# The first normalisation moved from VectorE to ScalarE, with the step tables rewritten

## The chip, the cores and the metric

One Trainium2 chip, all eight cores, each with its own sequence; nothing is exchanged between them. The metric is the device time of the slowest core in microseconds. In the profile PE is TensorE, DVE VectorE, ACT ScalarE, POOL GpSimd and SP SyncE.

## The reference, cut to what matters

Each core takes one sequence of 1024 tokens of width 128 through a Mamba-like layer, a layer norm, a routed feed-forward part (FFN) and two more layer norms:

```
h   = layernorm(x) * norm_w + norm_b
x_, z = split(h @ in_proj.T)
x_  = silu(causal_conv4(x_) + conv_b)
dt, B, C = split(x_ @ x_proj.T)
dt  = softplus(dt @ dt_proj.T + dt_b)
state[t] = exp(dt[t] * A) * state[t-1] + dt[t] * x_[t] * B[t]
y   = sum_n(state * C) + x_ * D
x1  = layernorm(x + (y * silu(z) @ out_proj.T + x))
m   = mix(x1)                        # three neighbouring tokens
hid = m @ W1[p] + b1[p]              # 9 paths of width 32
p*  = argmax(tanh(m @ Wo1 + bo1) @ Wo2 + bo2)
f   = layernorm(x1 + hid[p*] @ W2[p*] + b2[p*]) * gamma + beta
out = layernorm(x1 + f)
```

The change concerns the line `x1 = layernorm(...)`, that is `(v - mean) * rstd` over 128 channels.

## The kernel before, in words

The 1024 tokens are cut into five chunks of 156, 248, 248, 248 and 124. A chunk has 8 scan units, each 128 partitions by four segments of the chunk's length, so there are 40 units, numbered 0 to 39; chunk c holds units 8c to 8c+7. For a unit, ACT makes the decays exp(dt*A) (L884, four instructions in two halves), DVE or POOL makes the product with B (L1217 on DVE for two units of four, L1048 on POOL for the others), DVE runs the scan (L1234), POOL multiplies the states by C (`times_c`, L1069), and PE sums over the states into PSUM (`sum_states`, L588). `save_states` (L1060, POOL) carries the last states of four units to the next chunk; it waits for the scan of the fourth. A scan needs its decays; `times_c` needs its scan; decays of unit s+1 need the scan of unit s-1.

Around this scan run the other steps. For each chunk c: project, convolve and softplus for a later chunk (DVE: L1157 and L1160, `softplus_small`; POOL: L1076 and L1081, `softplus_sum`), and behind the chunk the gate (L1242), the output projection (L602, L606), the statistics of the first layer norm (DVE: L1251, L1255), the inverse root (ACT: `inverse_root`, L893, L895), the normalisation `norm1` (DVE: L1262, one instruction for each token tile, source in PSUM), the transpose of x1 (L615), its copy (L903), and the FFN of the group: `mix` (L625), HB with the scores (L633, L658), HA (L633, L927), `choose` on DVE (L1274 to L1282), `masks` (L682), `keep_chosen` (L1291) and the second product (L708). POOL adds beta to x1 (`x1b`, L1129) and scales w1 once (`w1m`, L1123, three instructions).

Every engine runs one list in order. Each list is written out by a loop over half steps q (q = 2s is the even half step of unit s, q = 2s+1 the odd one). A step stands at `before(c, NAME)` or `past(c, NAME)`, where numbers come from tables: PAST for groups 0 to 2, NEAR for group 3, LAST for group 4. A step of one engine may have to wait for another at any place; whatever stands behind it on its engine then waits too. PSUM banks for the small matrix steps are shared out by the table BANK; the jobs of a bank follow each other, and PE waits until the job before was read out.

The output projection groups hold 1, 2, 2, 2 and 1 token tiles; groups 2 and 3 take four rows more (`x1e`), so `norm1` has 1, 2, 3, 3 and 1 instructions.

Of the kernel before, what the change touches and what calls it, by code (L numbers as in the profile page):

```python
# [57 lines left out]

BEFORE = dict(TRANSPOSE=-24, PROJ_XA=-21, PROJ_XB=-21, SILU=-19, PROJ_DBL=-18, PROJ_DT=-17, SOFT=-15, POOL_SOFT=-12,
              PROJ_Z=-13, PROJ_B=-7)  # L60
PAST = dict(X1B=10, GATE0=-5, GATE1=2, OUT0=2, OUT=2, STAT1=5, ROOT1=5, NORM1=6, X1T=7, MIX=8, HB=11, HA=14,
            HA_ACT=14, SCORES=13, CHOOSE=15, CHOICE=15, CHOICE8=15, KEEP=18, DVE_KEEP=18, SECOND0=21, SECOND=23,
            STAT2=24, ROOT2=24, NORM2=26, ROOT3=34, NORM3=36, OUT3=37)

NEAR = dict(X1B=7, GATE0=-6, GATE1=2, OUT0=2, OUT=2, STAT1=4, ROOT1=3, NORM1=5, X1T=7, MIX=10, HB=11, HA=12,
            HA_ACT=14, SCORES=13, CHOOSE=13, CHOICE=15, CHOICE8=15, KEEP=17, DVE_KEEP=17, SECOND0=20, SECOND=22,
            STAT2=23, ROOT2=23, NORM2=24, ROOT3=31, NORM3=30, OUT3=39)
LAST = dict(X1B=7, GATE0=-7, GATE1=1, OUT0=3, OUT=5, STAT1=3, ROOT1=0, NORM1=5, X1T=6, TABLE=10, HB=14, HA=19,
            HA_ACT=21, SCORES=15, CHOOSE=13, CHOICE=21, CHOICE8=28, KEEP=22, DVE_KEEP=16, SECOND0=14, SECOND=31,
            STAT2=21, ROOT2=32, NORM2=27, ROOT3=33, NORM3=28, OUT3=29)  # L70
# [17 lines left out]
def past(c, name):  # L88
    return 2 * W * (c + 1) + (PAST, NEAR, LAST)[max(0, c - NC + 3)][name]
# [75 lines left out]
def build(nc, x_in, head_in, convw_in, mid_in, tail_in, out):  # L165
# [6 lines left out]
    with ExitStack() as ctx:  # L172
        def sb(name, shape, dt=f32):
            return ctx.enter_context(nc.sbuf_tensor(name, shape, dt))
# [4 lines left out]
        def sem(name):  # L179
            return ctx.enter_context(nc.semaphore(name))  # L180
# [608 lines left out]
        def _(act):  # L789
# [99 lines left out]
            def inverse_root(i, group):  # L889
# [96 lines left out]
            for q in range(2 * STEPS):  # L986
# [146 lines left out]
        def _(dve):  # L1133
# [13 lines left out]
            def root_ready(i, group):  # L1147
                dve.wait_ge(rs_ready[i], LN_GROUPS[i].index(group) + 1)
# [319 lines left out]
```

## Time and profile before

| what | us |
|---|---|
| median of 3 runs | 197.19 (195.91 to 197.92) |
| the profiled execution, its own time | 195.24 |
| its span, first to last instruction, slowest core (7) | 193.5 |
| spans of the eight cores | 189.7 to 193.5 |
| busy on core 7: PE, DVE, ACT, POOL | 140.4, 146.3, 129.2, 128.2 |

The 1.7 us between the profiled time and the span lie around the program. Rows are of core 7 unless they say otherwise. Times in timelines count from the start of that core's span. An instruction's idle time before it stands in brackets with what ended it.

### The profile page before, as it was taken

What the parts mean: (1) busy time and instruction counts of PE and PEld (TensorE: products, weight loads), DVE (VectorE), ACT (ScalarE), POOL (GpSimd) and SP (SyncE); (2) the same over time, 40 slices, a digit from 0 to 9 for tenths busy, and PEclk for the clock granted to TensorE, in tenths of its full rate; (3) what the DMA queues carried; (4) which work ended last, traced back from release to release, by engine and by line L of the source; (5) the groups of instructions that cost most, each with busy time, mean ns of one, the idle gap of its engine ahead of it and who ended that gap; (6) DMA issues with size and microseconds to landing.
All of it is one profiled execution on the core that took longest, in us unless ns stands there. A gap on an engine that the chain in (4) does not pass through costs nothing.

```text
span 193.5 us, 2649 instructions; the slowest of 8 cores (189.7 to 193.5 us)
## 1 busy us (share of the span) xinstructions
PE 140.4 (73%) x778; PEld 89.6 (46%) x778; DVE 146.3 (76%) x245; ACT 129.2 (67%) x310; POOL 128.2 (66%) x103
## 2 busy tenths in 40 slices
PE   7885848789557579535656956799778797858970
PEld 2375735348325147224233742476362475437840
DVE  5456953891799999799997669979987689974513
ACT  4446954984894778890947999155793948954832
POOL 0178132696698999996999999495989549420000
PEclk9999965557955858995795885579965799988555
DMA  4915340779773892063793003164000000000100
GB/s 77 283 72 132 85 86 10 177 197 190 179 162 99 218 209 53 7 146 90 190 225 90 0 3 105 44 123 101 0 0 0 3 0 27 2 3 2 41 27 14
DMA packets 10000, 16.80 MB, mean 87 GB/s; under 512 B 2561, under 2 KB 7297, under 8 KB 9986
## 3 DMA queue, kind: packets, MB, share of 16 engines
q1 hardware_dynamic: 9986, 16.63, 36.0%
q8 instruction: 6, 0.10, 0.2%
q14 instruction: 8, 0.07, 0.2%
HBM read 14.03 MB, written 2.59 MB: 86 GB/s over the span
## 4 chain that ended last, share of the span: by engine, by line
PE 30%; POOL 22%; ACT 16%; issue 13%; DVE 9%; DMA 7%; SPq 2%; POOLq 0%; DVEq 0%; ACTq 0%
POOL yc L1069 11%; POOL st L1048 6%; PE by_bank L588 3%; ACT dec L884 3%; DVE st L1234 3%; PE bank L606 3%; DMA du_rep<-du_rows 2%; PE bank L633 2%; PE bank L498 2%; ACT L967 2%; ACT L954 2%; PE dec L557 2%; POOL dtv L1076 2%; PE bank L625 2%; DMA bc_rep<-bc_rows 2%
## 5 line engine op out<-in xcount | busy, mean ns | idle before, releaser
L1069 POOL TENSOR_TENSOR yc<-st,bc_rep 128x992 f32<-128x992 f32 (+2 forms) x39 | 70.1, 1808 | 22.1 <-DVE st L1234 22.1
L1234 DVE TENSOR_TENSOR_SCAN st<-dec,st 128x996 f32<-128x996 f32 (+2 forms) x40 | 73.6, 1856 | 12.6 <-ACT dec L884 12.5
L884 ACT ACTIVATE dec<-dt_rep,head 128x248 f32<-128x248 f32 (+2 forms) x156 | 58.7, 421 | 6.3 <-DVE st L1234 6.2
L1048 POOL TENSOR_TENSOR st<-du_rep,bc_rep 128x992 f32<-128x992 f32 (+2 forms) x18 | 35.5, 1974 | 2.9 <-DMA du_rep<-du_rows 2.9
L588 PE MATMUL by_bank<-yc,mid 128*32 128x248 f32 (+2 forms) x320 | 27.0, 430 | 7.0 <-POOL yc L1069 6.8
L1217 DVE TENSOR_TENSOR st<-du_rep,by_bank 128x992 f32<-128x992 f32 (+2 forms) x18 | 18.1, 1008 | 5.2 <-DMA du_rep<-du_rows 5.2
L498 PE MATMUL bank<-ht,wcx 128*128 128x248 f32 (+2 forms) x80 | 20.9, 433 | 0.7 <-ACT ht L797 0.7
L498 PEld LDWEIGHTS bank<-ht,wcx 128*128 128x128 f32 x80 | 17.9, 263 | 4.6 <-issue 2.0
L588 PEld LDWEIGHTS by_bank<-yc,mid 128*32 128x32 f32 x320 | 8.6, 124 | 18.0 <-POOL yc L1069 11.5
L606 PE MATMUL bank<-tail,zs 128*128 128x128 f32 (+1 forms) x36 | 8.7, 378 | 7.9 <-DVE zs L1242 7.9
L893 ACT ACTIVATE rs<-mv,eps 128x2 f32<-128x2 f32 (+2 forms) x14 | 4.1, 292 | 12.8 <-DVE mv L1255 7.3
L573 PE MATMUL by_bank<-xd,mid 32*128 32x248 f32 (+2 forms) x20 | 7.1, 495 | 6.7 <-DVE st L1206 3.2
L1157 DVE SCALAR_TENSOR_TENSOR sp_t<-sp_t,sp_y 128x496 f32<-128x496 f32 (+1 forms) x4 | 10.3, 2582 | 2.2 <-ACT sp_t L848 2.0
L822 ACT ACTIVATE zs<-bank 128x496 f32<-128x496 f32 (+1 forms) x4 | 2.1, 527 | 13.7 <-PE bank L524 13.7
L606 PEld LDWEIGHTS bank<-tail,zs 128*128 128x128 f32 (+1 forms) x36 | 6.0, 228 | 10.3 <-DVE zs L1242 8.4
L633 PE MATMUL bank<-xm,tail 128*128 128x256 f32 (+3 forms) x18 | 8.1, 560 | 2.1 <-ACT u L810 0.8
L954 ACT ACT_TABLE_LOAD x7 | 9.0, 1283 | 0.1
L967 ACT ACT_TABLE_LOAD x7 | 9.0, 1283 | 0.1
L573 PEld LDWEIGHTS by_bank<-xd,mid 32*128 32x128 f32 x20 | 4.5, 265 | 8.8 <-issue 7.3
L524 PE MATMUL bank<-ht,head 128*128 128x248 f32 (+2 forms) x20 | 7.5, 523 | 1.3 <-ACT dtv L850 1.3
L551 PE MATMUL bank<-xd,mid 97*128 97x248 f32 (+1 forms) x16 | 5.4, 474 | 4.2 <-ACT xd L833 4.2
L585 PE MATMUL by_bank<-u,diag_d 128*128 128x248 f32 (+2 forms) x20 | 6.8, 430 | 1.0 <-DVE zs L1242 1.0
(178 smaller groups left out, 243.1 us busy)
## 6 DMA issues: line engine op xcount, KB each, us to landing
bc_rep<-bc_rows SPq DMA_DIRECT2D x12, 248.0 KB, 4.7
dt_rep<-dt_rows SPq DMA_DIRECT2D x24, 124.0 KB, 3.6
du_rep<-du_rows SPq DMA_DIRECT2D x24, 124.0 KB, 4.0
tail<-in_tail SPq DMA_DIRECT2D x1, 800.0 KB, 9.0
dt_rows<-dtv SPq DMA_DIRECT2D x6, 124.0 KB, 1.9
du_rows<-duv SPq DMA_DIRECT2D x6, 124.0 KB, 1.9
bc_rep<-bc_rows SPq DMA_DIRECT2D x4, 156.0 KB, 3.3
bc_rep<-bc_rows SPq DMA_DIRECT2D x4, 124.0 KB, 2.6
```

Of the source, the lines that this page charges most:

```text
L498: last = mm(cols, wcx[:, i, k * P:(k + 1) * P], ht[:, START[c] + i:START[c + 1] + i], start=i == 0, stop=i == DC - 1)
L573: last = mm(b_bank[:, i * CH[c]:(i + 1) * CH[c]], bsel[DR:DR + 2 * DS, i, :], xd[DR:DR + 2 * DS, c % 2, 0:CH[c]], start=True, stop=True)
L588: last = mm(y_bank[DW * j:DW * j + DW, 0:CH[c]], ssum[:, :], products_of(s)[:, j, :], start=False, stop=n == NG - 1)
L606: last = mm(cols[0:rows, i, :], g[:, k, t * P:t * P + rows], wo[:, k, :], start=False, stop=k == BLK - 1 and i == 0)
L633: return mm(dst, w1[:, cols], mixed_of(c), start=True, stop=True)
L884: last = activate(cols[:, j, 1:], times[:, j, :], ACT.Exp, scale=a_cols[:, J * k + j, n:n + 1])
L954: table("silu_and_others")
L967: table("natural_log_exp_and_others")
L1048: tt(segments(s)[:, :, 1:], replicas(du_rep, c)[:, :, k, :], bc_of(c)[:, 0, n, :].unsqueeze(1).broadcast_to([P, J, CH[c]]), ALU.mult).then ...
L1069: tt(products_of(s), segments(s)[:, :, 1:], bc_of(c)[:, 1, n, :].unsqueeze(1).broadcast_to([P, J, CH[c]]), ALU.mult).then_inc(cmul_done, 1)
L1217: tt(segments(s)[:, :, 1:], replicas(du_rep, c)[:, :, k, :], b_bank[:, i * CH[c]:(i + 1) * CH[c]].unsqueeze(1).broadcast_to([P, J, CH[c]]) ...
L1234: nc.vector.tensor_tensor_scan(states, dec[s % 2][:, 0:size], states, 0.0, ALU.mult, ALU.add).then_inc(scan_done, 1)
```

## The change

`norm1` of groups 0 to 3 now has two parts. DVE makes a bias, nb1 = -mean * rstd, one column for each tile, in one SCALAR_TENSOR_TENSOR with both tensors, mv and rs, in SBUF. ACT then makes x1 = rstd * v + nb1 in one ACTIVATE for each tile, and it, not DVE, frees the PSUM bank of the projection. Group 4 stays on DVE.

The tables are rewritten: some steps move by one to four half steps, `w1m` on POOL goes from half step 40 to 45, and some bank jobs change place. Of the tables one pair of lines stands here, the rest of the diff in full:

```diff
-            STAT2=24, ROOT2=24, NORM2=26, ROOT3=34, NORM3=36, OUT3=37)
+            STAT2=24, ROOT2=24, NORM2=26, ROOT3=34, NORM3=35, OUT3=38, NORM1_ACT=6)
...
-LASTBANK = dict(out=5, HB=5, HA0=5, scores=3, choice=6, MA0=2, MB=5, Y=4)
-BANK = dict(transpose=1, x=0, dbl=1, dt=0, z=0, out=1, x1t=1, mix=1, HB=1, HA0=0, HA1=0, scores=1, choice=1, MA0=1,
-            MA1=0, MB=0, Y=0)
+LASTBANK = dict(out=5, HB=3, HA0=5, scores=6, choice=6, MA0=2, MB=5, Y=4)
+BANK = dict(transpose=0, x=0, dbl=1, dt=0, z=0, out=1, x1t=1, mix=1, HB=1, HA0=0, HA1=1, scores=1, choice=1, MA0=1,
+            MA1=1, MB=0, Y=0)
...
-MIXW = 40
+MIXW = 45
...
+        nb1 = sb("nb1", [P, TILES])
...
+        nb1_ready = sem("nb1_ready")
...
+            def norm1(c):
+                act.wait_ge(nb1_ready, c + 1)
+                src = bank_of("out", c)[:, :].rearrange("p (i m) -> p i m", m=DM)
+                for i, (t, rows, dst) in enumerate(out_rows(c)):
+                    last = activate(dst, src[0:rows, i, :], ACT.Identity, scale=rs[1][0:rows, 0, t:t + 1],
+                                    bias=nb1[0:rows, t:t + 1])
+                last.then_inc(free_sem("out", c), 1)
...
+                    if c < NC - 1 and q == past(c, "NORM1_ACT"):
+                        norm1(c)
...
             def norm1(c):
                 root_ready(1, OUT_ALL[c])
+                if c < NC - 1:
+                    a, b = OUT_ALL[c]
+                    stt(nb1[:, a:b], mv[1][:, a:b, 0], -1.0, rs[1][:, 0, a:b], ALU.mult, ALU.mult
+                        ).then_inc(nb1_ready, 1)
+                    return
                 src = out_source(c)
```

DVE at the first normalisation of group 1, before and with the change. L1217 (L1229) is the product for unit 20, the first L1234 (L1246) behind it the scan of unit 19:

```order
L1255 BN_AGGR mv<-bn 128x2 x2
L1217 TENSOR_TENSOR st<-du_rep,by_bank 128x4x248
L1262 TENSOR_SCALAR x<-bank,mv,rs 128x128 x2
L1234 SCALAR_TENSOR_TENSOR st<-dec,st 128x996
L1217 TENSOR_TENSOR st<-du_rep,by_bank 128x4x248
```

```order
L1267 BN_AGGR mv<-bn 128x2 x2
L1229 TENSOR_TENSOR st<-du_rep,by_bank 128x4x248
L1274 SCALAR_TENSOR_TENSOR nb<-mv,rs 128x2
L1246 SCALAR_TENSOR_TENSOR st<-dec,st 128x996
L1229 TENSOR_TENSOR st<-du_rep,by_bank 128x4x248
```

Two instructions that read PSUM have become one that reads two tensors of SBUF, in the same place ahead of the same scan. Group 0 reads the same, with units 12 and 11 and one tile.

POOL in the same stretch, from the softplus of chunk 3 on. L1069 (L1081) are `times_c` of units 17 and 18, then 19, 20 and so on; L1060 (L1072) is `save_states` behind unit 19:

```order
L1081 TENSOR_TENSOR duv<-dtv,u 128x496
L1069 TENSOR_TENSOR yc<-st,bc_rep 128x992 x2
L1048 TENSOR_TENSOR st<-du_rep,bc_rep 128x4x248
L1123 TENSOR_SCALAR w1m<-tail,head 128x320 x3
L1060 COPY st<-st 128x16
L1069 TENSOR_TENSOR yc<-st,bc_rep 128x992
L1048 TENSOR_TENSOR st<-du_rep,bc_rep 128x4x248
L1069 TENSOR_TENSOR yc<-st,bc_rep 128x992 x3
```

```order
L1093 TENSOR_TENSOR duv<-dtv,u 128x496
L1081 TENSOR_TENSOR yc<-st,bc_rep 128x992 x2
L1060 TENSOR_TENSOR st<-du_rep,bc_rep 128x4x248
L1072 COPY st<-st 128x16
L1081 TENSOR_TENSOR yc<-st,bc_rep 128x992
L1060 TENSOR_TENSOR st<-du_rep,bc_rep 128x4x248
L1081 TENSOR_TENSOR yc<-st,bc_rep 128x992 x2
L1135 TENSOR_SCALAR w1m<-tail,head 128x320 x3
L1081 TENSOR_TENSOR yc<-st,bc_rep 128x992
```

The three `w1m` instructions have left the place ahead of `save_states` and stand behind `times_c` of unit 21.

ACT in the tail, behind the FFN of group 3. The `rs` pairs are inverse roots: 128x1 is that of `norm1` of group 4, 128x3 that of the last norm of group 2, whose normalisation is the x3 row:

```order
L940 ACTIVATE hid<-bank 9x256
L893 ACTIVATE rs<-mv,eps 128x1
L895 ACTIVATE rs<-rs 128x1
L893 ACTIVATE rs<-mv,eps 128x3
L895 ACTIVATE rs<-rs 128x3
L816 ACTIVATE hn<-xt,nb,rs 128x128 x3
L903 ACTIVATE x1t<-bank 128x128
```

```order
L950 ACTIVATE hid<-bank 9x256
L895 ACTIVATE rs<-mv,eps 128x3
L897 ACTIVATE rs<-rs 128x3
L895 ACTIVATE rs<-mv,eps 128x1
L897 ACTIVATE rs<-rs 128x1
L818 ACTIVATE hn<-xt,nb,rs 128x128 x3
L913 ACTIVATE x1t<-bank 128x128
```

The two pairs have changed places.

## Rows read from the trace of the kernel before

**Rows 1.** The page, the chain that ended last, by line.
```profile
POOL yc L1069 11%; POOL st L1048 6%; PE by_bank L588 3%; ACT dec L884 3%; DVE st L1234 3%; PE bank L606 3%; DMA du_rep<-du_rows 2%; PE bank L633 2%; PE bank L498 2%; ACT L967 2%; ACT L954 2%; PE dec L557 2%; POOL dtv L1076 2%; PE bank L625 2%; DMA bc_rep<-bc_rows 2%
```

**Rows 2.** Windows of core 7: length; busy PE, PEld, DVE, ACT, POOL; clock.
```profile
61.50:87.50 26.00, 17.18 (x108) 9.58 (x106) 24.47 (x16) 21.52 (x48) 25.99 (x15) 0.83 0.53 128
90.20:120.60 30.40, 21.52 (x129) 12.26 (x127) 25.61 (x25) 23.99 (x54) 30.30 (x18) 0.72 0.41 102
121.00:137.00 16.00, 14.89 (x83) 9.78 (x84) 14.59 (x23) 6.27 (x19) 11.28 (x8) 0.77 0.40 81
```

**Rows 3.** Timeline of POOL, 60 to 102 us: start us, length us.
```profile
61.57 4.21 POOL L1069 TENSOR_TENSOR yc<-st,bc_rep 128x992 f32<-128x992 f32 x2
65.71 2.31 POOL L1048 TENSOR_TENSOR st<-du_rep,bc_rep 128x992 f32<-128x992 f32 x1
67.94 0.24 POOL L1060 COPY st<-st 128x16 f32<-128x16 f32 x1
...
91.47 4.19 POOL L1069 TENSOR_TENSOR yc<-st,bc_rep 128x992 f32<-128x992 f32 x2
95.61 2.30 POOL L1048 TENSOR_TENSOR st<-du_rep,bc_rep 128x992 f32<-128x992 f32 x1
97.89 3.20 POOL L1123 TENSOR_SCALAR w1m<-tail,head 128x320 f32<-128x320 f32 x3
```

**Rows 4.** Timeline of DVE at the first two normalisations.
```profile
64.92 0.40 DVE L1262 TENSOR_SCALAR x<-bank,mv,rs 128x128 f32<-128x128 f32 x1
...
95.12 0.72 DVE L1262 TENSOR_SCALAR x<-bank,mv,rs 128x128 f32<-128x128 f32 x2
...
95.76 2.22 DVE L1234 TENSOR_TENSOR_SCAN st<-dec,st 128x996 f32<-128x996 f32 x1
```

**Rows 5.** Timelines of DVE and POOL around softplus.
```profile
83.28 4.73 DVE L1157 SCALAR_TENSOR_TENSOR sp_t<-sp_t,sp_y 128x496 f32<-128x496 f32 x1
...
117.97 2.87 DVE L1157 SCALAR_TENSOR_TENSOR sp_t<-sp_t,sp_y 128x248 f32<-128x248 f32 x1
...
83.10 2.32 POOL L1048 TENSOR_TENSOR st<-du_rep,bc_rep 128x992 f32<-128x992 f32 x1
...
85.36 2.13 POOL L1069 TENSOR_TENSOR yc<-st,bc_rep 128x992 f32<-128x992 f32 x1
...
88.95 1.24 POOL L1076 TENSOR_TENSOR dtv<-dtv,sp_t 128x496 f32<-128x496 f32 x1 [1.46 <-DVE sp_t L1160]
```

**Rows 6.** Timeline of DVE on core 2, the same softplus step.
```profile
114.55 1.02 DVE L1157 SCALAR_TENSOR_TENSOR sp_t<-sp_t,sp_y 128x248 f32<-128x248 f32 x1
```

**Rows 7.** Forms of one line: count, shortest/median/longest ns, first and last start.
```profile
L1197 DVE SCALAR_TENSOR_TENSOR nb<-mv,rs x3: 122/161/164, 155.7 to 183.5; 128x2 f32<-128x2 f32 x2, 128x3 f32<-128x3 f32 x1
...
L1262 DVE TENSOR_SCALAR x<-bank,mv,rs x7: 374/401/410, 64.9 to 158.9; 128x128 f32<-128x128 f32 x7
...
L816 ACT ACTIVATE hn<-xt,nb,rs x7: 479/481/494, 159.2 to 186.1; 128x128 f32<-128x128 f32 x7
```

**Rows 8.** Timelines of DVE and POOL at the third normalisation.
```profile
130.37 0.73 DVE L1262 TENSOR_SCALAR x<-bank,mv,rs 128x128 f32<-128x128 f32 x2 [1.16 <-ACT rs L895]
...
133.61 0.21 POOL L1060 COPY st<-st 128x16 f32<-128x16 f32 x1 [2.23 <-DVE st L1234]
```

**Rows 9.** Timelines of PE and DVE in the FFN of group 2.
```profile
148.11 1.65 PE L633 MATMUL bank<-xm,tail 128*128 128x384 f32 x2 [0.67 <-ACT hid L927]
...
152.34 1.02 DVE L1291 TENSOR_TENSOR hid<-hid,bank 128x384 f32<-128x384 f32 x2
```

**Rows 10.** Timelines of ACT and DVE in the tail.
```profile
176.35 0.29 ACT L893 ACTIVATE rs<-mv,eps 128x1 f32<-128x1 f32 x1 [4.34 <-DVE mv L1255]
...
176.79 0.28 ACT L893 ACTIVATE rs<-mv,eps 128x3 f32<-128x3 f32 x1
...
178.83 0.28 ACT L903 ACTIVATE x1t<-bank 128x128 f32<-128x128 f32 x1
...
177.34 0.16 DVE L1197 SCALAR_TENSOR_TENSOR nb<-mv,rs 128x3 f32<-128x3 f32 x1 [1.02 <-ACT rs L895]
```

More of the change, by code:

```diff
@@ L60 @@
               PROJ_Z=-13, PROJ_B=-7)
-PAST = dict(X1B=10, GATE0=-5, GATE1=2, OUT0=2, OUT=2, STAT1=5, ROOT1=5, NORM1=6, X1T=7, MIX=8, HB=11, HA=14,
-            HA_ACT=14, SCORES=13, CHOOSE=15, CHOICE=15, CHOICE8=15, KEEP=18, DVE_KEEP=18, SECOND0=21, SECOND=23,
-            STAT2=24, ROOT2=24, NORM2=26, ROOT3=34, NORM3=36, OUT3=37)
-NEAR = dict(X1B=7, GATE0=-6, GATE1=2, OUT0=2, OUT=2, STAT1=4, ROOT1=3, NORM1=5, X1T=7, MIX=10, HB=11, HA=12,
-            HA_ACT=14, SCORES=13, CHOOSE=13, CHOICE=15, CHOICE8=15, KEEP=17, DVE_KEEP=17, SECOND0=20, SECOND=22,
-            STAT2=23, ROOT2=23, NORM2=24, ROOT3=31, NORM3=30, OUT3=39)
@@ L68 @@
-LAST = dict(X1B=7, GATE0=-7, GATE1=1, OUT0=3, OUT=5, STAT1=3, ROOT1=0, NORM1=5, X1T=6, TABLE=10, HB=14, HA=19,
-            HA_ACT=21, SCORES=15, CHOOSE=13, CHOICE=21, CHOICE8=28, KEEP=22, DVE_KEEP=16, SECOND0=14, SECOND=31,
-            STAT2=21, ROOT2=32, NORM2=27, ROOT3=33, NORM3=28, OUT3=29)
+PAST = dict(X1B=7, GATE0=-5, GATE1=2, OUT0=2, OUT=2, STAT1=5, ROOT1=5, NORM1=6, X1T=7, MIX=9, HB=11, HA=14,
+            HA_ACT=14, SCORES=12, CHOOSE=14, CHOICE=15, CHOICE8=15, KEEP=16, DVE_KEEP=18, SECOND0=20, SECOND=23,
+            STAT2=24, ROOT2=24, NORM2=26, ROOT3=34, NORM3=35, OUT3=38, NORM1_ACT=6)
@@ new lines @@
+NEAR = dict(X1B=7, GATE0=-6, GATE1=2, OUT0=2, OUT=2, STAT1=4, ROOT1=4, NORM1=5, X1T=7, MIX=10, HB=11, HA=12,
+            HA_ACT=14, SCORES=13, CHOOSE=13, CHOICE=15, CHOICE8=15, KEEP=16, DVE_KEEP=16, SECOND0=20, SECOND=22,
+            STAT2=23, ROOT2=25, NORM2=24, ROOT3=32, NORM3=29, OUT3=45, NORM1_ACT=5)
+LAST = dict(X1B=10, GATE0=-7, GATE1=1, OUT0=3, OUT=5, STAT1=2, ROOT1=4, NORM1=5, X1T=6, TABLE=11, HB=15, HA=18,
+            HA_ACT=22, SCORES=17, CHOOSE=11, CHOICE=21, CHOICE8=29, KEEP=22, DVE_KEEP=14, SECOND0=12, SECOND=31,
+            STAT2=17, ROOT2=31, NORM2=25, ROOT3=35, NORM3=33, OUT3=30)
```

## The prediction

> **What bounds the kernel now.** I read the chain that ended last, then the windows, then the timelines of POOL and DVE. Among the chain's lines POOL's `times_c` leads with 11% of the span [rows 1]. The windows say where: from 61.5 to 87.5 us POOL is busy 25.99 of 26.00, from 90.2 to 120.6 us 30.30 of 30.40, and DVE in these two 24.47 and 25.61 [rows 2]. So for 56 us POOL has no gap, and DVE runs just ahead of it with 1.5 and 4.8 us to spare. From 121 to 137 us the picture turns: POOL has 11.28 of 16.00 and PE 14.89 [rows 2]; here the projection and the FFN of group 1 on PE carry the chain. The tail, around and behind 176 us, is one serial chain through DVE, ACT and PE [rows 10].
>
> The normalisations to be moved lie at 64.92 (group 0), 95.12 (group 1), 130.37 (group 2) and near 158.6 us (group 3), all on DVE directly ahead of a scan [rows 4, 7, 8].
>
> **The work taken from DVE.** Nine of L1262's instructions and two for the four extra rows leave DVE, about 0.4 us each when alone [rows 7], 0.32 us in a row (0.72 for two) [rows 4]: 0.3, 0.6, 1.0 and 1.0 us by group, 2.9 us in all. In groups 0 and 1 DVE isn't the engine without gaps, so this alone gives nothing there. What comes in its place, the bias, is short when POOL is idle: its twin L1197 took 0.12 to 0.16 us [rows 7].
>
> **The bias against POOL.** This is the term that decides. L1262 reads PSUM and started while `times_c` ran (61.57 + 4.21 = 65.78) [rows 3]; it took its normal 0.40 us [rows 4]. The bias reads mv and rs, both in SBUF. The nearest rows for a DVE instruction with two SBUF tensors while POOL runs are those of L1157. At 83.28 us it was issued under POOL's product (83.10 + 2.32) and took 4.73 us, to 88.01: it let the product end, let `times_c` run as well (85.36 + 2.13 = 87.49), and only then ran. POOL's gap of 1.46 us before 88.95 is just L1157 and L1160 running one after the other. At 117.97 us the same cost 2.87 us [rows 5]. All L1197 instructions of before ran with POOL idle, so the trace shows no short one under a running POOL. The bounds are 0.1 us (it isn't held up) and the whole wait to the next gap of POOL; I take the wait, since L1157 is the row of the same kind, two SBUF tensors in a SCALAR_TENSOR_TENSOR.
>
> How long the wait is depends on who goes first when POOL ends one instruction and has the next one ready. Over the eight cores the softplus step gives 18 such meetings; POOL's next went first in 15 (the two in [rows 5] among them), DVE in 3 (one of them took 1.02 us [rows 6]). I take POOL.
>
> The Trainium skill, page SBUF — State Buffer, section Who interferes with whom, has the rule that a VectorE instruction with two SBUF inputs contends with a GpSimd instruction that reads SBUF and that the second to issue is blocked until the first finishes. The 4.73 us row agrees that it is blocked, and shows a longer block than to the end of one instruction. If the bias were held only to the end of the first, groups 0 and 1 would cost some 0.1 us each and not 2.2; that is the rival "short wait" below.
>
> Group 0: the bias is issued at 64.92, `times_c` ends at 65.78, the product of unit 14 is ready and ends at 68.02 [rows 3]. The bias ends near 68.0, the scan of unit 11 (2.22 us [rows 4]) at 70.2, where it ended at 67.5 before. `save_states`, at 67.94 before [rows 3], waits for this scan; POOL has nothing else in its list and idles to 70.2. **+2.25 us.**
>
> Group 1: issued at 95.12, `times_c` ends at 95.66, the product of unit 22 at 97.91 [rows 3, 4]. Scan of unit 19 to about 100.1. Before, `w1m` (3.20 us) stood ahead of `save_states` and covered such a delay [rows 3]; now it stands four instructions later, so POOL idles from 97.9 to 100.1 and does `w1m` all the same. **+2.2 us.** Both losses pass on: POOL has no gap up to 120.6, and L1157 of chunk 4 waits for the end of POOL's run [rows 5].
>
> Group 2: x1b of this group moves ahead of POOL's product for unit 30 and waits for ACT's norm, so POOL is empty when the bias comes. The 2.23 us that POOL idled before 133.61 [rows 8] are used up by the later product; about 0. Were the bias held, up to +1.1. Group 3: the bias follows a scan for which POOL itself waits; about 0, at worst one `times_c` of chunk 4, half as wide as the one of 2.13 us [rows 5], so 1.1 us.
>
> **The work given to ACT.** Nine ACTIVATEs near 0.48 us (L816 as the nearest form [rows 7]) and two for the extra rows, between two halves of a unit's decays. The longest set, three, is 1.4 us, and the scan running meanwhile takes 2.22, so the next scan still finds its decays. ACT was busy 21.52 and 23.99 us of the two stretches [rows 2], so 0.5 and 1.0 us fit. I take 0; if the cover fails in group 1, where HB waits for `mix`, up to +0.5. ACT now waits in its list for the bias; behind it are the second half of the decays and the copy of x1, both needed later than the delayed scan.
>
> **The other steps.** HA of group 2 gets two banks: PE's wait of 0.67 us before 148.11 goes [rows 9]: -0.65. But `masks` of that group now has both parts in one bank, so the second waits until `keep_chosen` has read the first: about one L1291 of half the 1.02 us [rows 9], +0.5. POOL's later `times_c` of unit 28 delays PE by some 0.35 ahead of HA. Sum of the middle **+0.2 us**, uncertain by 0.8. `choose` moves ahead of a scan that waited for ACT's decays: 0. `transpose`, KEEP on PE, SCORES: 0, each within a wait of its engine.
>
> In the tail the inverse root of group 2's last norm moves ahead of that of `norm1` of group 4, into ACT's idle 4.34 us before 176.35. Before, DVE's nb at 177.34 waited for it and x1 stood behind; now x1 can start at 176.9 instead of 177.42, and ACT's copy of x1 some 0.65 us ahead of 178.83 [rows 10]: **-0.65 us.** All behind it is serial.
>
> Sum: 2.25 + 2.2 + 0.2 - 0.65 = **+4.0 us**, from the profiled execution's 195.24 to 199.2. That execution lies 1.95 us under the median of the runs shown, so on the median 197.19 + 4.0 = **201.2 us**. A measurement of this kernel tells about 1%, 2 us, from no change.
>
> **The rivals.**
> *One long wait.* In one of the two groups the bias gets in at the first end of an instruction, as 3 of 18 did. Then +2.25 - 0.45 = +1.8: 199.0 us. For it: two of those three fell in the same step on two cores, so a win may belong to the place and then holds for most cores.
> *Short wait.* The bias isn't held, or goes next everywhere. The scans then start within 0.1 us of before: +0.2 + 0.2 - 0.65 = -0.25: 196.9 us. For it: the bias has one to three columns, and no row shows so short a one blocked.
> *Faster, DVE sets the pace.* If the bias is free and the scans of groups 2 and 3 are what POOL and PE wait for (POOL idles 2.23 us for unit 27's scan [rows 8]), the freed 1.0 - 0.15 us count in both: -0.85 - 0.75, with -0.65 for HA's bank and -0.65 in the tail: -2.9: 194.3 us. It decides when the scans of units 27 and 35 end earlier and the step behind them begins earlier by as much. Against it: PE, with 14.89 of 16.00 us, carries the first of these stretches [rows 2].
>
> **How the numbers follow.** Two long waits 0.45, one 0.20, short wait 0.20, faster 0.15. The forecast is the first, 201.2, with its own range of 199.8 to 203.0 (the +1.1 of group 2 and the uncertain 0.8 of the middle). The range for all reaches from 195.7, below the short wait less the middle's 0.8, up to 202.9, leaving out the faster case and the top. Faster than 195.2: 0.15. Slower than 199.2: the first case and half of the second, 0.55. Within: 0.30.
>
> **What would show it.** L1274 of group 0 and of group 1 at 2.5 to 3.1 us each, ending as POOL's product ends, and a gap of about 2.2 us on POOL ahead of L1072 in both places. In group 1 `w1m` behind two more `times_c`, not shortening POOL's stretch. In the tail x1 of group 4 about 0.5 us after its inverse root's start. I am wrong if L1274 takes 0.2 us under a running POOL, or if POOL closes the gaps later by idle time that I hold for absent.

## The result, and the profile after

The changed kernel took 201.57 us (median of 4 runs, 201.3 to 202.4), the kernel before 197.13 us (4 runs, 195.91 to 197.92): a ratio of 1.023, with a 95% interval of 1.019 to 1.028. It is slower by more than the noise; whether by 2% or more, the interval leaves open. The profiled executions are 201.3 us with a longest span of 199.5 us (core 5), and 195.24 us with 193.5 us before. Executions, and in the profiles cores, in which part of the chip ran in a slower state at a lower clock are left out of every comparison: that leaves one run each for f1, f3, f4, e4 and e9, which rest on their profiles, and of the profiled executions of f1, e4, f6 and f3 six, seven, four and two cores.

First the forecast's main term. The timelines of DVE and POOL, core 5 of the changed kernel, groups 0 and 1, the places of [rows 3, 4]:

```profile
66.17 0.87 DVE L1274 SCALAR_TENSOR_TENSOR nb<-mv,rs 128x1 f32<-128x1 f32 x1
66.96 2.22 DVE L1246 TENSOR_TENSOR_SCAN st<-dec,st 128x996 f32<-128x996 f32 x1
...
95.98 0.55 DVE L1274 SCALAR_TENSOR_TENSOR nb<-mv,rs 128x2 f32<-128x2 f32 x1
```

```profile
62.84 4.18 POOL L1081 TENSOR_TENSOR yc<-st,bc_rep 128x992 f32<-128x992 f32 x2
66.98 2.29 POOL L1060 TENSOR_TENSOR st<-du_rep,bc_rep 128x992 f32<-128x992 f32 x1
69.25 0.21 POOL L1072 COPY st<-st 128x16 f32<-128x16 f32 x1
...
92.31 4.20 POOL L1081 TENSOR_TENSOR yc<-st,bc_rep 128x992 f32<-128x992 f32 x2
96.47 2.29 POOL L1060 TENSOR_TENSOR st<-du_rep,bc_rep 128x992 f32<-128x992 f32 x1
98.73 0.21 POOL L1072 COPY st<-st 128x16 f32<-128x16 f32 x1
```

The bias is held: 0.87 us for a row of one column. But it ends at 67.04, as POOL's `times_c` does (62.84 + 4.18 = 67.02), not at the end of the product behind it. The same on all eight cores (0.85 to 0.88, and 0.55 to 0.56 in group 1). The scan starts 0.5 us later than it would behind the 0.40 us normalisation of before, and POOL has no gap ahead of its COPY. So the +2.25 and +2.2 us are not there. Then where are the 4.4 us?

I cut every core's execution at the starts of PE's product with `diag_d` (L585, now L587), which opens each y: d1 is the first, d7 and d8 the two of chunk 3, d9 and d10 those of chunk 4. Worked out from those rows of PE's timeline, medians over the cores, in us; "sum" adds the five stretches. Each row is one execution, so a difference of two rows need not be that of the medians of runs: the change adds 6.0 us in the sums and 4.4 in the medians, since the profiled execution of before lies 1.9 us under its median.

```
kernel            d1-d7  d7-d8  d8-d9  d9-d10  d10-end   sum
before             94.2   12.0   17.0    11.0     25.4   159.6
changed            95.9   11.4   19.9    11.1     27.3   165.6
e1 move alone      94.2   12.8   18.9    12.5     27.3   165.7
e2 order alone     96.3   12.1   17.2    10.3     25.9   161.8
e6 last alone      94.2   12.0   17.0    11.0     29.7   163.9
e4 banks back      95.7   11.4   20.8     9.7     24.5   162.1
e3 x1b back        95.8   12.1   17.3     9.7     27.4   162.3
f1 fill mid        95.9   11.4   14.9     9.7     27.3   159.2
f2 fill both       95.7   11.4   14.9     9.9     28.0   159.9
f3 before fill     94.5   12.0   17.3     9.7     28.8   162.3
f4 fill all        96.0   11.4   14.5     9.9     23.9   155.7
f6 order, filled   96.5   12.1   14.1     9.9     23.9   156.5
e9 wide           100.5   11.3   17.0     9.7     27.4   165.9
f5 mix back        94.1   11.3   15.1     9.9     23.8   154.2
```

Groups 0 and 1, where the forecast put its 4.45 us, lie in d1-d7, which grew by 1.7. The larger parts are d8-d9 (+2.9) and the tail (+1.9). The windows of just d8-d9 show what differs there. Columns: length; busy PE, PEld, DVE, ACT, POOL with counts; granted clock; the DMA's share and GB/s. Core 5 of before:

```profile
137.50:154.40 16.90, 13.54 (x74) 6.94 (x75) 12.63 (x17) 11.35 (x29) 12.53 (x9) 0.72 0.00 1
```

Cores 5 and 0 of the changed kernel, in the same execution:

```profile
141.00:161.10 20.10, 16.37 (x76) 8.47 (x76) 12.60 (x17) 12.66 (x32) 13.95 (x10) 0.58 0.00 1
...
139.90:156.10 16.20, 12.47 (x76) 6.52 (x75) 12.55 (x17) 12.51 (x32) 13.74 (x10) 0.79 0.01 1
```

The last two are one program doing one stretch, with the same counts and the same DVE, ACT and POOL busy times within 0.2 us. One core takes 3.9 us longer, and what differs is PE's busy time, 16.37 for 12.47, and its granted clock, 0.58 for 0.79. Six more cores take 19.8 to 20.0 us. PE's timeline on core 5 shows where the level was lost:

```profile
140.97 0.69 PE L587 MATMUL by_bank<-u,diag_d 128*128 128x248 f32 x2
143.94 1.05 PE L590 MATMUL by_bank<-yc,mid 128*32 128x248 f32 x8 [2.29 <-POOL yc L1081]
144.93 1.45 PE L660 MATMUL bank<-head,ones 1*128 1x9 f32 x6
...
154.75 0.50 PE L684 MATMUL bank<-oh_t,pathsel 9*128 9x384 bf16 x1 [0.65 <-DVE hid L1308]
...
156.59 1.74 PE L604 MATMUL bank<-xt,ident 128*128 128x128 f32 x6
158.12 3.12 PE L608 MATMUL bank<-tail,zs 128*4 128x128 f32 x12
```

PE waited 2.29 us for `times_c` of unit 28, which x1b now stands ahead of (POOL itself waits 3.10 us for ACT's x1e before x1b on this core). Behind this wait the y sums, the scores and the output projection run at the lower of TensorE's two levels (1.2 for 2.4 GHz): eight y sums in 1.05 us, where they take 0.63 at the upper, and PE comes back to the upper only at 160. The wait alone doesn't settle it. Core 0 of the same execution waits as long, and its y sums behind the wait are at the upper level:

```profile
142.91 0.63 PE L590 MATMUL by_bank<-yc,mid 128*32 128x248 f32 x8 [2.29 <-POOL yc L1081]
```

That core falls at 145 us and is back before 152, ahead of its output projection. The product of L602/L604 took 1.02 us on core 5 of before and 1.74 here. That PE at the lower level is the engine that the others wait for in d8-d9 is so far only likely; f1 below tests it.

The tail repeats it. On cores 4 and 5 of the changed kernel, PE's FFN products of group 3:

```profile
178.54 1.30 PE L710 MATMUL bank<-tail,hid 128*128 128x128 f32 x8
...
182.18 1.91 PE L710 MATMUL bank<-tail,hid 128*128 128x128 f32 x8
```

Core 4 (the first line) does d10 to the end in 24.4 us, core 5 in 27.2. Before, the tail took 24.4 to 27.6, so cores differed there too.

The page's chain of waits moved with it: POOL `times_c`, 11% before [rows 1], is 5% of the span. PE's share is 37%, where it was 30%, and POOL's 9%, where it was 22%:

```profile
PE 37%; ACT 21%; DVE 19%; issue 13%; POOL 9%; DVEq 0%; POOLq 0%; ACTq 0%
```

The windows that answer to [rows 2], of core 5, show POOL still without gaps in the first and losing 1.3 us in the second, at a lower clock than before in the last two:

```profile
61.50:87.50 26.00, 18.65 (x111) 10.70 (x109) 24.30 (x18) 20.40 (x46) 25.92 (x16) 0.80 0.49 119
90.20:120.60 30.40, 23.33 (x122) 13.82 (x122) 23.80 (x23) 22.22 (x49) 29.12 (x18) 0.67 0.37 90
121.00:137.00 16.00, 14.42 (x89) 9.25 (x89) 14.47 (x22) 9.29 (x27) 10.59 (x7) 0.72 0.45 97
```

### The profile page after: what moved, and what is told of

It reads as the page before. It is cut to its first block, busy times and chain, and to the rows that moved or that the text cites. A ratio compares the mean times of both kernels' runs of the same rounds, so it can differ in the third digit from the quotient of the medians.

```text
span 199.5 us, 2653 instructions; the slowest of 8 cores (193.1 to 199.5 us)
## 1 busy us (share of the span) xinstructions
PE 149.2 (75%) x778; PEld 95.1 (48%) x778; DVE 143.9 (72%) x240; ACT 132.9 (67%) x319; POOL 128.0 (64%) x103
## 4 chain that ended last, share of the span: by engine, by line
PE 37%; ACT 21%; DVE 19%; issue 13%; POOL 9%; DVEq 0%; POOLq 0%; ACTq 0%
DVE st L1246 8%; PE bank L500 7%; ACT dec L886 5%; POOL yc L1081 5%; PE by_bank L575 3%; ACT L977 3%; PE by_bank L590 3%; POOL st L1060 3%; PE bank L627 3%; DVE st L1229 2%; PE bank L553 2%; DVE sp_t L1169 2%; ACT L964 2%; PE dec L559 2%; DVE st L1218 2%
## 5 line engine op out<-in xcount | busy, mean ns | idle before, releaser
L1081 POOL TENSOR_TENSOR yc<-st,bc_rep 128x992 f32<-128x992 f32 (+2 forms) x39 | 70.0, 1806 | 26.3 <-DVE st L1246 26.1
L1246 DVE TENSOR_TENSOR_SCAN st<-dec,st 128x996 f32<-128x996 f32 (+2 forms) x40 | 73.7, 1858 | 11.4 <-ACT dec L886 11.3
L1060 POOL TENSOR_TENSOR st<-du_rep,bc_rep 128x992 f32<-128x992 f32 (+2 forms) x18 | 35.4, 1967 | 2.1 <-DMA du_rep<-du_rows 2.1
L590 PE MATMUL by_bank<-yc,mid 128*32 128x248 f32 (+2 forms) x320 | 28.1, 442 | 5.3 <-POOL yc L1081 5.3
L500 PE MATMUL bank<-ht,wcx 128*128 128x248 f32 (+2 forms) x80 | 20.8, 429 | 0.7 <-ACT ht L799 0.7
L1229 DVE TENSOR_TENSOR st<-du_rep,by_bank 128x992 f32<-128x992 f32 (+2 forms) x18 | 18.1, 1005 | 4.4 <-DMA du_rep<-du_rows 4.4
L590 PEld LDWEIGHTS by_bank<-yc,mid 128*32 128x32 f32 x320 | 8.1, 125 | 16.6 <-POOL yc L1081 9.1
L608 PE MATMUL bank<-tail,zs 128*128 128x128 f32 (+1 forms) x36 | 9.8, 416 | 7.5 <-DVE zs L1254 7.5
L895 ACT ACTIVATE rs<-mv,eps 128x2 f32<-128x2 f32 (+2 forms) x14 | 4.1, 295 | 11.4 <-DVE mv L1267 7.4
L608 PEld LDWEIGHTS bank<-tail,zs 128*128 128x128 f32 (+1 forms) x36 | 6.7, 252 | 10.4 <-DVE zs L1254 7.9
L1141 POOL TENSOR_TENSOR x1b<-x,tail 128x384 f32<-128x384 f32 (+2 forms) x3 | 2.2, 724 | 12.1 <-DVE x L1279 8.9
L1169 DVE SCALAR_TENSOR_TENSOR sp_t<-sp_t,sp_y 128x496 f32<-128x496 f32 (+1 forms) x4 | 6.6, 1646 | 2.3 <-ACT sp_t L850 2.3
```

Of the source, the lines that this page charges most:

```text
L500: last = mm(cols, wcx[:, i, k * P:(k + 1) * P], ht[:, START[c] + i:START[c + 1] + i], start=i == 0, stop=i == DC - 1)
L590: last = mm(y_bank[DW * j:DW * j + DW, 0:CH[c]], ssum[:, :], products_of(s)[:, j, :], start=False, stop=n == NG - 1)
L608: last = mm(cols[0:rows, i, :], g[:, k, t * P:t * P + rows], wo[:, k, :], start=False, stop=k == BLK - 1 and i == 0)
L1060: tt(segments(s)[:, :, 1:], replicas(du_rep, c)[:, :, k, :], bc_of(c)[:, 0, n, :].unsqueeze(1).broadcast_to([P, J, CH[c]]), ALU.mult).then ...
L1081: tt(products_of(s), segments(s)[:, :, 1:], bc_of(c)[:, 1, n, :].unsqueeze(1).broadcast_to([P, J, CH[c]]), ALU.mult).then_inc(cmul_done, 1)
L1169: steps.did(stt(t_, t_, 1.0, y, ALU.subtract, ALU.subtract))
```

## The experiments

**Halves of the change.** The question: is it the move of the normalisation or the order? e1 has the new code with the old tables of steps and banks (and `NORM1_ACT` at 6, 5 near the end); e2 has the new tables and banks with the old code. e6 and e4 take one part each.

e1:
```
-PAST, NEAR, LAST, LASTBANK, BANK, MIXW of the changed kernel
+PAST, NEAR, LAST, LASTBANK, BANK, MIXW of before
+PAST: NORM1_ACT=6   NEAR: NORM1_ACT=5
```


> The move of norm1 to ScalarE alone, in the old order, with the old banks. If the new order and what TensorE is granted under it cost the time (theory A): the bias takes 0.1 us more in each of groups 0 and 1, DVE loses 2.9 us of work that nothing waits for, so a ratio of 0.995 to 1.005 to the kernel before. If the move itself costs (theory B: the bias held, ScalarE late with its decays, xm late): 1.015 to 1.025, with the scans behind the bias 1 us later than before or ScalarE's decays ending DVE's waits. As the prediction put it (a long wait in groups 0 and 1): 1.02 as well, with L1274 at 2 to 3 us there.

Measured: 201.42 us against 196.69 us, 1.026 [1.017, 1.035]. The move alone is as slow as the whole change, which theory A had excluded. The stretches say how: nothing up to d7, then +0.8, +1.9, +1.5 and +1.9. The first of these is a hold. DVE, then POOL, of core 5 at the third group:

```profile
130.38 1.70 DVE L1274 SCALAR_TENSOR_TENSOR nb<-mv,rs 128x3 f32<-128x3 f32 x1 [0.76 <-ACT rs L897]
132.00 2.22 DVE L1246 TENSOR_TENSOR_SCAN st<-dec,st 128x996 f32<-128x996 f32 x1
...
129.77 2.29 POOL L1060 TENSOR_TENSOR st<-du_rep,bc_rep 128x992 f32<-128x992 f32 x1
134.28 0.21 POOL L1072 COPY st<-st 128x16 f32<-128x16 f32 x1 [2.23 <-DVE st L1246]
```

The bias came just behind the start of POOL's product and waited to its end, 1.70 to 1.96 us on all eight cores. POOL then waited 2.23 us for the scan, where that wait was 1.29 on the same core before. All behind it is 0.9 us late, and PE's wait ahead of L587 at d8 is 1.79 us for 1.25. From there to d9 PE has the lower level on all eight cores; core 0 over d8-d9:

```profile
140.60:159.60 19.00, 17.25 (x75) 9.39 (x76) 12.71 (x17) 11.09 (x29) 12.53 (x9) 0.50 0.00 1
```

So the move costs 0.9 us directly in the old order. The rest comes with the lower level, as the clock shows; no run of e1 with the waits filled tests that.

e2:
```
 before's code
-its PAST, NEAR, LAST, LASTBANK, BANK, MIXW = 40
+those of the changed kernel, MIXW = 45
```


> The new tables of steps and banks alone, norm1 left on DVE. Theory A (order): 1.015 to 1.025 to the kernel before, with the output projection of group 3 (PE L604, L608) and mix at about twice the time of before. Theory B (the move costs): 0.995 to 1.00, the tail's step being worth -0.65 us. If both are needed (the order was made for the move and norm1 on DVE is late in it): above 1.025.

Measured: 199.62 us, 1.016 [1.007, 1.024]. The order costs too: +2.1 us up to d7, while the medians of the stretches behind it, some longer and some shorter, add only 0.1. Its eight cores run one program and spread over d8-d9 with the granted clock of that stretch: 0.78 with 15.8 us, 0.69 with 16.6 and 16.7, 0.70 with 17.2 and 17.3, 0.63 to 0.64 with 18.5 (three cores). Either half alone costs time, and the costs of the halves don't add up to that of the whole (+6.1 and +2.2 against +6.0 in the sums). The reading that fits is that whatever moves PE's waits throws the level anew.

e6:
```
 before
-LAST, LASTBANK
+those of the changed kernel
```


> Only the order of the last group's steps and its banks, the rest as before. If the loss comes with the steps of the last group (the trace shows it from 155 us on): 1.012 to 1.022. If it comes from the middle order (the steps of groups 1 to 3), whose lateness reaches TensorE there: 0.995 to 1.00, since only the tail's -0.65 us is left.

Measured: 200.08 us, 1.017 [1.009, 1.026]. Up to d10 it is the kernel before, so the last group's table has no part in the loss in d8-d9. The tail is 4.3 us longer, but for a reason that the changed kernel hasn't: ACT's timeline shows its tables loaded four times there, since an inverse root falls between the two loads that the order asks for:

```profile
179.31 1.28 ACT L1011 ACT_TABLE_LOAD   x1
180.60 1.28 ACT L893 ACT_TABLE_LOAD   x1
181.90 0.30 ACT L893 ACTIVATE rs<-mv,eps 128x2 f32<-128x2 f32 x1
182.21 1.28 ACT L895 ACT_TABLE_LOAD   x1
183.51 0.20 ACT L895 ACTIVATE rs<-rs 128x2 f32<-128x2 f32 x1
184.50 1.28 ACT L1014 ACT_TABLE_LOAD   x1
```

In the changed kernel there are two (L1023, L1026). For the tail this run decides nothing.

e4:
```
 changed kernel
-LASTBANK, BANK
+those of before
```


> The changed kernel with the banks of before. If the banks (masks with both parts in one bank, 0.5 us, and HA in two, -0.65 us) matter as the prediction's middle term says: within 0.5 us of the changed kernel, ratio 1.020 to 1.025 to the kernel before. If HA in two banks is what pushes TensorE into its idle time and lower level: 1.00 to 1.01.

Measured: one run of 198.26 us against 196.69. With HA in one bank PE waits 0.67 us again, and d8-d9 is 20.8 us for 19.9: the new banks seem worth 0.9 there, though the granted clock differs too (0.59 for some 0.66). The 2.29 us wait stands as in the changed kernel. With the old banks d9-d10 (9.7 for 11.1) and the tail (24.5 for 27.3) came out at the upper level, and the sum is 3.5 us below that of the changed kernel.

e3, the place of x1b:
```
-PAST = dict(X1B=7,
+PAST = dict(X1B=10,
```


> The changed kernel with x1b of group 2 back behind POOL's product (X1B=10 for 7), the place it had before. In the move alone the bias of group 2 took 1.7 to 2.0 us there, held to the end of POOL's product, and POOL's wait for the scan grew from 1.29 to 2.23 us. If the new place of x1b is what spares the bias that hold: L1274 of group 2 at 1.7 us again, for 0.16, all behind it 0.9 us later, 1.02 to 1.03 to the kernel before. If the hold was of the old order alone: L1274 at 0.2 us and PE's wait of 2.29 us ahead of the y sum of unit 28 some 1 us shorter, 1.005 to 1.02.

Measured: 200.45 us against 195.02, 1.031 [1.017, 1.044]. The bias of group 2 is held again, 1.03 to 1.08 us on seven cores and 2.17 on the eighth, for 0.16 to 0.17; d7-d8 is 12.1 for 11.4. So x1b's new place does spare that hold. But the same place made PE's long wait. On core 1 of e3:

```profile
141.51 0.69 PE L587 MATMUL by_bank<-u,diag_d 128*128 128x248 f32 x2 [0.72 <-DVE zs L1254]
142.92 0.63 PE L590 MATMUL by_bank<-yc,mid 128*32 128x248 f32 x8 [0.73 <-POOL yc L1081]
143.88 1.45 PE L660 MATMUL bank<-head,ones 1*128 1x9 f32 x6 [0.34 <-ACT hid L928]
```

Without the 2.29 us wait d8-d9 takes 17.3 us for 19.9. Both readings of the expectation were half right. But PE still fell ahead of the scores (1.45 us above, for 0.83 at the upper level), and over all its runs e3 isn't faster than the changed kernel (1.031 against 1.023 of before), so this run doesn't show that the wait is what costs the 2.6 us. With e9 below, which keeps the wait and takes 17.0 us, it is shown not to decide alone.

**Is the level the cause, or does it only go along?** f1 gives PE work in its waits: products of the identity with itself, into columns of the y bank that nothing reads. They leave the result untouched.

```
+def fill(place, i):
+    for _ in range(FILL.get((place, i), 0)):
+        mm(y_bank[:, 256:384], ident[:, :], ident[:, :], start=False, stop=False)
 def sum_states(s):
     ...
+    fill("sum", s)
     pe.wait_ge(cmul_done, s + 1)
```


> The changed kernel with 17 idle-time matmuls (128x128 with the identity, into unused columns of the y bank, their result not read) ahead of PE's waits in the middle: 1 and 10 ahead of the y sums of units 27 and 28, 3 ahead of choice and 3 ahead of the second masks of group 2. Theory A (what costs is that TensorE stands at its lower level from 143 to 160 us, after the wait of 2.29 us): the stretch from the second y of chunk 3 to the first of chunk 4 falls from 19.9 to some 16.5 us, granted clock of 152 to 160 us from 0.6 to above 0.8, ratio to the kernel before 1.000 to 1.010. Rival (the waits on other engines set this stretch, the clock only goes with them): no gain, 17 x 0.17 us of matmuls in the way, 1.02 to 1.03.

Measured: one run of 195.55 us against 195.02 for the kernel before. Core 1, PE's timeline and the window of d8-d9:

```profile
138.80 2.40 PE L582 MATMUL by_bank<-head 128*128 128x128 f32 x20
141.26 0.62 PE L597 MATMUL by_bank<-yc,mid 128*32 128x248 f32 x8
141.81 0.83 PE L668 MATMUL bank<-head,ones 1*128 1x9 f32 x6
...
150.48 1.02 PE L611 MATMUL bank<-xt,ident 128*128 128x128 f32 x6
151.34 1.98 PE L615 MATMUL bank<-tail,zs 128*4 128x128 f32 x12
```

```profile
138.30:153.20 14.90, 13.61 (x108) 9.21 (x108) 12.51 (x17) 12.57 (x33) 13.75 (x10) 1.00 0.01 1
```

The filler (L582; its ten products show as twenty records) stands where the wait was, and the granted clock is 1.00 from there to 160 us. d8-d9 takes 14.9 or 15.0 us on all six cores, 5.0 less than in the changed kernel and 2.1 less than before, with the busy times of DVE, ACT and POOL within 0.4 us of those of the changed kernel. So in the changed kernel the level is the cause of the long d8-d9; theory A stands here, its 16.5 us was too modest. Which of the four filled waits decides is not separated. The tail, unfilled, is 27.3 as in the changed kernel.

f2 adds `("sum", 35): 7, ("choice", 3): 4, ("MA0", 3): 5`.

> As f1, with 7 more ahead of the y sum of unit 35, 4 ahead of choice and 5 ahead of the masks of group 3. Theory A: the tail behind the last diagonal product falls as well, from 27.3 to some 24.5 us as on core 4 of the changed kernel, ratio 0.985 to 1.000. Rival: 1.02 to 1.04, as each filler lies ahead of work on the path.

Measured: 195.42 us, 0.9995 [0.991, 1.008]. The middle as in f1; the tail 28.0 us, 0.7 worse. PE fell all the same, at 169 us, because the filler of `choice` was issued behind the wait for its bank and so not in it (0.78 us left idle). It costs its own length there.

f3 puts 20 such products into the kernel before, at the waits of units 28, 29, 35 and of group 3.

> The kernel before with 3 fillers ahead of the y sums of units 28 and 29, 5 ahead of that of unit 35, 4 ahead of choice and 5 ahead of the masks of group 3. Theory A: the kernel before loses time at the lower level from 142 to 148, 152 to 155 and 172 to 175 us; if the fillers keep it up there, 0.985 to 0.995, if they come too few, 0.995 to 1.005. Rival: they cost their own length, 1.00 to 1.015.

Measured: one run of 197.72 us against 195.02, its profile 17.3 us in d8-d9 and 28.8 in the tail. PE's wait of 1.25 us at d8, where the y bank is in DVE's hands, and the one ahead of the bank for `choice` stayed unfilled. A miss: fillers that don't reach the waits bring nothing. The mean clock of d8-d9 did rise, to 0.81 or 0.82 from 0.71, but the output projection at its end stayed at the lower level (L609 took 1.74 us), and the stretch got no shorter: the level counts where PE's work is waited for. So what the kernel before would take with its level kept up is not known.

f4 puts the filler of `choice` ahead of the wait for its bank and fills the tail:
```
-bank = take("choice", c)
 fill("choice", c)
+bank = take("choice", c)
+FILL adds ("scores", 3): 1, ("MA0", 3): 6 (for 5), ("tanh", 4): 5
```


> The changed kernel with the idle-time matmuls of f1, those of choice now ahead of the wait for its bank, and more for the tail: 7 ahead of the y sum of unit 35, 1 ahead of the scores, 4 ahead of choice and 6 ahead of the masks of group 3, 5 ahead of the wait for tanh of group 4. In f2 TensorE fell to its lower level at 169 us, behind three waits of 0.57, 0.28 and 0.78 us, of which the fillers filled none. If filling two of them keeps the level, the tail behind the last diagonal product takes 24.5 to 25.5 us for 28.0, and the ratio to the kernel before is 0.975 to 0.99. If the fall comes all the same (the 0.57 us ahead of HB is not filled): 27 to 28 us in the tail, 0.995 to 1.01.

Measured: one run of 191.15 us against 197.00. Windows of core 1, then the same of core 5 of the changed kernel:

```profile
143.00:152.00 9.00, 8.00 (x62) 4.54 (x61) 7.79 (x14) 7.50 (x25) 8.20 (x8) 1.00 0.01 2
152.00:160.00 8.00, 8.00 (x82) 6.35 (x80) 6.47 (x18) 6.37 (x23) 5.83 (x6) 1.00 0.06 17
160.00:168.00 8.00, 7.37 (x61) 5.38 (x62) 6.81 (x21) 6.90 (x15) 3.84 (x4) 1.00 0.01 2
168.00:176.00 8.00, 7.38 (x61) 6.01 (x60) 6.04 (x21) 4.89 (x14) 0.46 (x1) 1.00 0.09 26
```

```profile
143.00:152.00 9.00, 7.55 (x32) 4.21 (x32) 6.27 (x9) 5.67 (x13) 7.23 (x6) 0.54 0.00 0
152.00:160.00 8.00, 7.06 (x35) 3.25 (x36) 4.33 (x7) 5.03 (x18) 4.72 (x4) 0.50 0.01 2
160.00:168.00 8.00, 6.53 (x67) 4.83 (x65) 6.49 (x18) 5.55 (x19) 4.46 (x5) 0.93 0.06 17
168.00:176.00 8.00, 7.04 (x46) 4.29 (x38) 5.65 (x17) 5.64 (x12) 4.26 (x4) 0.81 0.00 0
```

The clock is 1.00 from 143 to 176 us, and the tail takes 23.8 or 23.9 us on every core, less than the 24.5 expected. All in all 155.7 us against 165.6 for the changed kernel and 159.6 for the one before, which has no fillers that work.

**What the move is worth when the level doesn't decide.** f6 is e2 with f4's fillers.

> The new order and banks with norm1 left on DVE, and the fillers of f4. It compares with f4 alone: what the move to ScalarE is worth when TensorE's level is the same. From the pair order alone against changed kernel, the stretch between the diagonal products of chunk 3 is 12.1 against 11.4 us. If the move pays there and nowhere else, f4 is 0.7 us (0.3%) faster; if it pays in groups 3 and 2 both, as in the prediction's rival that DVE sets the pace, 1.5 us; if it costs, f6 is faster.

Measured: 191.59 us against 197.00, 0.977 [0.965, 0.989]. Against f4 it needs 12.1 us for 11.4 in d7-d8, 14.1 for 14.5 in d8-d9 and 0.5 more up to d7: 0.8 us in the sum, for the move. It is the difference of one profile each, and one core of the four of f6 took 15.6 us in d8-d9, at a clock of 0.89; the medians of runs, 191.15 (one run) and 191.59, differ by 0.4. In any case it is far below the 2.9 us of work that left DVE.

**Who goes first when POOL ends.** e9 puts a wide instruction of the bias's kind ahead of it in groups 0 and 1, its result unused.
```
+if c < 2:
+    stt(wide[:, 1], wide[:, 0], -1.0, wide[:, 0], ALU.mult, ALU.mult)
 stt(nb1[:, a:b], mv[1][:, a:b, 0], -1.0, rs[1][:, 0, a:b], ALU.mult, ALU.mult)
```


> The changed kernel with a second SCALAR_TENSOR_TENSOR on two SBUF tensors, 128x248, on scratch, right ahead of the bias in groups 0 and 1. If the bias got in at the first end of a POOL instruction because it is so short (theory N), the wide one waits past POOL's product too: some 3.0 us in group 0 and 2.8 us in group 1, a gap of 2 us on POOL behind it, and some 4 us longer in all. If the place decides, not the width (theory P), the wide one ends at the first end as well: at most 1.3 us, with a POOL gap of 0.3 to 0.6 us, and 1 to 1.5 us longer in all.

Measured: one run of 201.47 us against 197.00. Core 7, DVE and then POOL:

```profile
66.24 1.13 DVE L1276 SCALAR_TENSOR_TENSOR wide<-wide 128x248 f32<-128x248 f32 x1
67.29 2.22 DVE L1277 SCALAR_TENSOR_TENSOR nb<-mv,rs 128x1 f32<-128x1 f32 x1
...
67.06 2.44 POOL L1061 TENSOR_TENSOR st<-du_rep,bc_rep 128x992 f32<-128x992 f32 x1
71.72 0.22 POOL L1073 COPY st<-st 128x16 f32<-128x16 f32 x1 [2.22 <-DVE st L1247]
```

The wide one ends 0.3 us behind the end of `times_c` on all eight cores, so theory N is out: the width doesn't decide, which leaves the place (theory P). And what neither theory had: the one-column bias behind it meets the product, which has just begun, and is held for all of it, 2.22 us, with a gap of 2.22 us on POOL. The same in group 1. d1-d7 is 4.6 us longer than in the changed kernel, so such losses do pass on in full. Yet the sum is only 0.3 us up: d8-d9 took 17.0 us for 19.9 and d9-d10 9.7 for 11.1, as the shifted program found PE's level higher. On core 7, PE behind the wait for `times_c` of unit 28:

```profile
148.52 0.63 PE L591 MATMUL by_bank<-yc,mid 128*32 128x248 f32 x8 [2.28 <-POOL yc L1082]
```

The wait is that of the changed kernel, 2.28 or 2.29 us, and on all eight cores the y sums behind it take 0.63 us, the upper level; PE falls later. So a wait of this length may cost the level or not, and what else it takes is open.

**The order up to d7.** f5 is f4 with `MIX=8` for 9 and `MIXW = 40` for 45.

> f4 (the changed kernel with all fillers) with two steps of groups 1 and 2 back at their old places: mix ahead of project_b (MIX=8 for 9), and POOL's w1m two rows earlier (MIXW=40 for 45). In the order-alone kernel and in the changed one the four stretches from the third to the seventh diagonal product take 67.3 and 66.8 us, before 65.2. If these two steps cost that: 65.2 to 65.6 here, some 1.4 us less than f4, ratio to the kernel before 0.965 to 0.975. If another step does (the banks, x1b, KEEP): 66.8 again, 0.97 to 0.985. The fillers are counted for the new order; should the mix product land in the wait that they fill, the level may fall and the stretch after it take 17 to 20 us for 14.5.

Measured: 190.85 us against 197.35, 0.966 [0.961, 0.971]. d1-d7 is 94.1 us for 96.0: mix behind `project_b`, and w1m later, cost 1.9 us. In the changed kernel ACT shows the start of it, on core 5:

```profile
104.78 0.39 ACT L918 ACTIVATE xm<-bank 128x256 f32<-128x256 f32 x1 [4.42 <-PE bank L627]
```

In f5 that wait of ACT is 0.54 us on the same core, and before it had none. 0.6 us was given back in d8-d9 (15.1 for 14.5; four of the eight cores took 15.9, at a granted clock of 0.89 for 1.00). f5 beats the kernel before, which isn't filled, by 3.4%.

## Why the prediction was right or wrong

**The number and how it came.** 201.2 us were forecast, 201.57 measured, but not by the steps that I gave: that the numbers agree is luck. The 4.45 us of two long waits didn't come, and losses of about that size, for which I had no term, did. The step that failed is "who goes first when POOL ends one instruction and has the next one ready ... I take POOL".

- *The bias against POOL, +2.25 and +2.2 us.* Wrong on both groups and on all eight cores; 0.87 and 0.55 us at no cost to POOL. That a bias is held was right, and so was the price of a long hold: e9's took 2.22 us, left a gap of 2.22 us, and two of them lengthened d1-d7 by 4.6 us. I took the 15 of 18 softplus meetings [rows 5] for the habit of the kind, while they are only three or four places seen over eight cores. At one place the cores nearly always agree, so what counts is the number of places, and it was small. The Trainium skill, page SBUF — State Buffer, section Who interferes with whom, says that the second to issue is blocked until the first finishes. Behind it the rows agree: 0.87, 1.70 and 2.22 us, each to the end of the instruction running when it was issued. By that rule alone the short wait is the forecast. The 4.73 us of L1157 [rows 5] don't agree with it.
- *Group 2, about 0, at most +1.1.* Right for the order as changed (0.16 us, as x1b stood where the product did). In the old order e1 shows the case that I had as a bound: 1.70 to 1.96 us held, +0.9.
- *DVE's work, nothing gained.* Nearly right: 0.6 us in d7-d8, and 0.4 to 0.8 us in all by f4 against f6, for 2.9 us taken off. (I counted nine instructions and two more for the extra rows; it is nine with them, seven and two, on DVE as on ACT. The 2.9 us are those of nine.) The rival in which DVE sets the pace was wrong.
- *ACT's work, 0.* The instructions took 0.44 to 0.46 us for the estimated 0.48, and POOL shows no gap behind them in their groups. ACT's loss in group 1 is that of mix, an order's matter.
- *The middle, +0.2 ± 0.8.* This is the term that was mis-sized most. The new banks were worth some 0.9, by e4, if the level had no part in it. But I gave x1b's move "some 0.35 us" of delay for PE; PE's wait there became 2.29 us, and I charged waits by their length. On seven of eight cores PE then did most of d8-d9 at the lower level: +2.9 us, and 5.0 us against f1, where this wait and three others are filled. That this wait makes PE fall is not shown: core 0 and all cores of e9 have it and kept the upper level behind it. And I put w1m's shift down as covered: with mix it cost 1.9 (f5).
- *The tail, -0.65 us.* The moved inverse root did run in ACT's idle time. At the upper level the tail is 24.4 us on core 4, and 24.4 on core 5 of before: no gain that shows. At the lower, which seven cores had, it is 27.3, on cores 2 and 7 of before 27.5 and 27.6: a gain of 0.2 or 0.3. The +1.9 us of the table come from more cores being at the lower level.

My trace had all that was needed to see this risk. The granted clock in [rows 2] is 0.72 to 0.83, so PE was already changing levels, and in the third window PE was busy 14.89 of 16.00. A move that shifts or lengthens PE's waits in such a stretch can cost several times their length, or give as much back. I read the clock column and built no term on it. Of the rivals, the short wait is what happened at its own step; its 196.9 us fell short for the same missing term. My range of 199.8 to 203.0 also doesn't follow from its two parts below: 201.2 less 0.8 is 200.4.

What remains open: why DVE lost the softplus meetings and wins these. At 83.28 us of before L1157 lost; at the same step of the changed kernel it ended just behind the first end of a POOL instruction (2.17 us on core 5). What, beside the wait of 2.29 us, makes PE fall in d8-d9. And how much of the 4.4 us is the level's: the changed kernel was filled with success and the kernel before was not (f3), so the two orders were never compared with the level out of both.

## What to carry to other kernels

Where the granted clock in a window lies between 0.50 and 1.00, look whether PE falls and rises there; if so, price each new wait of PE by the work behind it at the other level, and compare cores of one execution, which run the same program and show both prices. Before judging a reordering of some tenths of a microsecond, take the level out of it: put unread products into PE's waits, ahead of the wait itself, in both kernels, and compare again. Here the changed kernel went from 2.3% above the unfilled kernel before to 3% below it, which tells what filling is worth and not what the change is. And count places, not instances, when a trace is to tell who goes first.

## What the runs showed that I had not expected

- Ten products in one wait of 2.29 us, and seven more nearby, moved d8-d9 from 19.9 to 14.9 us; the granted clock, 0.58 to 0.67 on seven cores, went to 1.00.
- At the two normalisations a DVE instruction waiting at the end of a POOL instruction, 1, 2 or 248 columns wide, went next on 8 of 8 cores; the one right behind it was held 2.22 us.
- In one execution of the kernel before, d1 lay between 30.6 and 33.6 us on the eight cores, and the same program met different levels on them.
- Extra delay may shorten what follows: e9 lost 4.6 us up to d7 and got 4.4 of it back by d10.
- The same PE wait of 2.28 or 2.29 us was followed by the lower level on seven cores of the changed kernel and by the upper on its core 0 and on all eight of e9.
